# Graph network, two layers: the seven priming steps of the node tiles ahead of the first sum's tile 0

## The diff under test

The steps -7 to -1 become a phase of their own, run on TensorE, VectorE, ScalarE and GpSimd ahead of tile 0 of the first sum; the steps 0 to 13 are spread over the 20 tiles. GpSimd interleaves the first five gathers of z with the last five priming steps. Field gathers stand two steps ahead of their tile, not seven. No work is added or left out.

```diff
-        STEPS = dict(sum1=(FIRST, 14), bridge1=(14, 16), hidden=(16, 27), bridge2=(27, 29), sum2=(29, 53), bridge3=(53, END))
+        STEPS = dict(start=(FIRST, 0), sum1=(0, 14), bridge1=(14, 16), hidden=(16, 27), bridge2=(27, 29), sum2=(29, 53), bridge3=(53, END))
...
             def step(self, k):
-                node(self.fetch_fields, k + 7, FREE)
+                node(self.fetch_fields, k + 2, FREE)
                 node(self.fetch_x, k + 7)
...
-                    for t in range(NG - 1):
-                        fetch(t)
+                    if s.first:
+                        for k in range(*STEPS["start"]):
+                            nodes.step(k)
+                            if k >= 1 - NG:
+                                fetch(k + NG - 1)
+                    else:
+                        for t in range(NG - 1):
+                            fetch(t)
...
+                    if s.first:
+                        for k in range(*STEPS["start"]):
+                            nodes_scalar(act, k)
                     carry(0)
...
+                for k in range(*STEPS["start"]):
+                    nodes_vector(dve, k)
                 sums(sum1)
...
+                for k in range(*STEPS["start"]):
+                    nodes_tensor(pe, k)
                 sums(sum1)
```

## The program it belongs to

```python
# layer 0: attention over 2500 edges, then two dense layers; x and the edges' rows as float32
x = _layernorm(x + L0(x, ...))          # (10000, 512)
# layer 1: two graph convolutions and their mean with x
def _graph_conv(x, W0, W1, b, diag, edge_vals, edge_src, edge_dst):
    self_term = diag[:, None] * (x @ W0)
    msgs = edge_vals[:, None] * (x @ W1)[edge_src]
    neigh = segment_sum(msgs, edge_dst, num_segments=n)
    return relu(self_term + neigh + b)
h = _graph_conv(x, W0_1, W1_1, b1, diag, edge_vals, edge_src, edge_dst)
h = _graph_conv(h, W0_2, W1_2, b2, diag, edge_vals, edge_src, edge_dst)
x = _layernorm(x + (h + x) * 0.5)
```

## Baseline

| what | value |
|---|---|
| time, median of 3 runs | 1210.78 us (1210.43 to 1212.61) |
| the profiled execution's own time | 1206.12 us |
| its span | 1204.4 us |
| granted TensorE clock, mean | 0.944 of full speed |
| busy: PE, DVE, POOL, ACT | 1042.1, 781.1, 782.3, 544.4 us |

### Its profile

The page is one execution under the profiler, slowest core; times in us unless marked ns, Lnnn a source line. Parts: engine busy times, 40 slices in busy tenths (PEclk is TensorE's granted clock), DMA queues, the critical chain, the costliest instruction groups (busy, mean ns, idle before and its releaser), DMA issues. The chain is left out here.

```text
span 1204.4 us, 15603 instructions
## 1 busy us (share of the span) xinstructions
PE 1042.1 (87%) x4756; PEld 797.5 (66%) x4756; DVE 781.1 (65%) x1801; ACT 544.4 (45%) x914; POOL 782.3 (65%) x767
## 2 busy tenths in 40 slices
PE   4699898966499999995899979999799899999884
PEld 2487676746388878871577757777577666766663
DVE  7766666638766677623677845555567666688874
ACT  3455555722244444431344533543344445566652
POOL 5368878733777756737866656565655575588873
PEclk9799999978699999995899989999899999999998
DMA  8522222120343354216654322222434486656682
GB/s 268 179 71 61 69 78 78 44 63 3 78 88 82 79 152 145 87 53 211 190 165 149 114 76 83 86 97 66 130 115 140 165 255 215 221 176 210 221 270 88
DMA packets 91702, 154.28 MB, mean 128 GB/s; under 512 B 36562, under 2 KB 36812, under 8 KB 91370
## 3 DMA queue, kind: packets, MB, share of 16 engines
q0 software_dynamic: 37200, 79.00, 22.3%
q1 hardware_dynamic: 53056, 71.79, 17.9%
q10 hardware_dynamic: 1364, 2.50, 0.7%
HBM read 102.07 MB, written 67.95 MB: 141 GB/s over the span
## 5 line engine op out<-in xcount | busy, mean ns | idle before, releaser
L190 PE MATMUL n_mm<-w_slot_hi,n_hi 128*128 128x512 f32 (+2 forms) x276 | 114.9, 416 | 1.1 <-DVE n_lo L2197 1.1
L1592 POOL DMA_INDIRECT out<-n_s,node_of x39 | 39.9, 1023 | 108.5 <-ACT n_s L1661 69.6
L190 PE MATMUL n_mm<-w_slot_lo,n_hi 128*128 128x512 f32 (+2 forms) x276 | 109.2, 396 | 0.0
L190 PE MATMUL n_mm<-w_slot_hi,n_lo 128*128 128x512 f32 (+2 forms) x276 | 109.1, 395 | 0.0
L330 ACT ACTIVATE waste<-key_row,key_col 125x2500 bf16<-125x2500 f32 x40 | 94.7, 2368 | 5.7 <-PEq L160 5.7
L297 POOL DMA_INDIRECT order<-node_i,place_i x79 | 77.6, 982 | 24.1 <-issue 24.1
L190 PE MATMUL n_mm<-w_dense_hi,n_hi 128*128 128x512 f32 x196 | 90.1, 460 | 2.6 <-DVE n_h L1715 2.6
L190 PE MATMUL n_mm<-w_dense_lo,n_hi 128*128 128x512 f32 x196 | 78.4, 400 | 0.0
L190 PE MATMUL n_mm<-w_dense_hi,n_lo 128*128 128x512 f32 x196 | 78.1, 399 | 0.0
L1586 POOL TENSOR_TENSOR n_xs<-n_xs,half_c 128x512 f32<-128x512 f32 (+1 forms) x59 | 76.2, 1293 | 2.1 <-DMA n_xs<-in_x,node_of 0.8
L1580 POOL DMA_INDIRECT n_xs<-in_x,node_of x59 | 59.4, 1007 | 17.2 <-issue 16.8
(11 more groups left out here) (395 smaller groups left out, 3346.2 us busy)
## 6 DMA issues: line engine op xcount, KB each, us to landing
neigh<-res SPq DMA_DIRECT2D x60, 256.0 KB, 2.9
x_src<-x SPq DMA_DIRECT2D x20, 256.0 KB, 2.0
z_rows<-z SPq DMA_DIRECT2D x20, 256.0 KB, 2.8
z_rows<-res SPq DMA_DIRECT2D x20, 256.0 KB, 2.3
n_xs<-x_src SPq DMA_DIRECT2D x20, 256.0 KB, 3.2
x_mid<-n_x SPq DMA_DIRECT2D x19, 256.0 KB, 2.1
m_mid<-n_h SPq DMA_DIRECT2D x19, 256.0 KB, 2.6
n_xs<-x_mid SPq DMA_DIRECT2D x19, 256.0 KB, 2.9
```

The costliest lines, as they stand in the source:

```text
L190: last = nc.tensor.matmul(bank[0:m, :], a[:, k, 0:m], b[:, k, :], start=(n == 0), stop=(n == 3 * KC - 1))
L1592: self.pool.indirect_dma_start(out, bass.IndirectOffsetOnAxis(ap=node_of[0:m, c:c + 1], axis=0), s2[c % NS][0:m, :], None, bounds_check=se ...
```

## Measured

The kernel needs nearly the same time, 0.44% more.

The kernel after takes 1215.43 us, the kernel before, run beside it, 1210.43 us (medians of 13 runs each). The ratio is 1.0044 with a 95% interval of 1.0031 to 1.0056: slower by about 5 us (3.8 to 6.8).

A forecast was written before the change was run, and what follows sets the result against it. PE, DVE and ACT work through in-order lists, and each sum tile waits for ScalarE's carry copy from the tile before. 1210.8 - 7 - 2 + 12 gave about 1214 us; forecast 1213.5 us, range 1206 to 1219 us.

The forecast's parts named there:

- About 7 us saved: Start of the node work: first dense product near 573 us instead of 580.23 us, about 7 us earlier.
- two tiles at the low clock then take 3.0 us each: Between first carry near 567 us and first dense product near 573 us: tiles 0 and 1 take 3.0 us each.
- may give 2 us more: Early steps, paced by GpSimd's list: a further gain of 2 us, since GpSimd is further ahead.
- 2 us each, 12 us in all: Steps 0 to 13: six more back-to-back tiles stall PE for the carry and VectorE for its bias, 12 us.
- where GpSimd has idle time: GpSimd's list: gathering fields two steps ahead, not seven, shifts five field gathers to later steps with idle time.
- The way to the other side: Back-to-back tiles overlap with VectorE and ScalarE slack, costing 4 us for six: 1206 us; chance of over 0.2% faster 0.25.

## Afterwards

### Why the prediction was right, and which of its terms were off

The main cause of the measured slowdown: with the priming steps moved ahead of tile 0, six more sum tiles lie among steps 0 to 13, and five of them follow another tile with no node step between (a pair). The second tile of a pair waits for ScalarE's copy of the running total, the carry. From the first dense product of step 0 to that of step 15 (below: the steps 0 to 15) TensorE needed 123.3 us in the kernel after and 106.7 us in the kernel before. With the carry left out for those five tiles, the steps 0 to 15 took 108.9 us instead of 123.2 us, and the kernel 1204.98 us instead of 1219.58 us. Both of these kernels have the key transposes and match matrices made early, during the priming; that by itself left the steps as they were, 123.2 us against 123.3 us.

- **Direction and size.** The prediction set a gain at the start against a stall at each doubled tile and came to 1213.5 us, with 1206 to 1219 us; 1215.43 us was measured. As a difference, it forecast 3 us more; 5 us were measured (3.8 to 6.8). That the sum came so close is partly luck: it had 9 us of gain against 12 us of price, the traces show 10.0 us against 16.6 us, so a gain and a price that were both too small partly cancelled.
- **"About 7 us saved" by the earlier start: too small, 10.0 us.** From the start of the stage to the first dense product the traces show 35.5 us before and 25.6 us after. The count of GpSimd's gathers was good: its third add of the constant to x ended 17.4 us after the first key transpose (565.66 less 548.22 us); the forecast, 563 less 544.7 us, was 18.3 us. The step that was off is "two tiles at the low clock then take 3.0 us each": from tile 0's sum to the dense product it took 3.9 us (569.85 to 573.78 us) and not 6.0 us, since tile 1's sum starts 2.87 us after tile 0's and the dense product follows it after 1.06 us, without waiting for a further carry. Split up, the field gathers alone gave 6.5 us of this and the separate phase alone 3.4 us.
- **The early steps, paced by GpSimd's list, "may give 2 us more": nothing.** With the carry left out at the pairs, the first three turns, from step 0 to step 3, took 18.7 us; before, 18.9 us. GpSimd being further ahead brought nothing that can be told from that.
- **"2 us each, 12 us in all" for the doubled tiles: the mechanism right, the size too small.** The steps 0 to 15 grew by 16.6 us: 13.3 us in the five turns with a pair, 3.4 us in the two turns behind a pair that ran at a low clock, 0.8 us for the sixth tile, and 0.9 us less in the others. Two things were not in the term. The first is TensorE's clock: behind two of the five stalls it fell to 1.2 GHz and the dense product took 4.7 us instead of 2.9 us. Filler matmuls in the stalls kept the clock at 2.4 GHz, and the steps 0 to 15 took 120.5 us instead of 123.2 us (with 1216.93 us for the kernel instead of 1219.58 us). The second is the length of the stall: the prediction took the chain from one tile to the next at the low clock and made it shorter by the faster matmuls. It had read that ScalarE is behind at that moment, but gave this no time of its own. ScalarE reaches the copy only after the two normalisations of the step before, and so the sums of tiles 10 and 11 started 3.2 us apart (628.70 and 631.91 us) in the kernel after, those of the other pairs 2.4 to 3.1 us; where no pair is, the next matmul starts 0.5 us after a sum (613.62 to 614.08 us before). The sixth tile is no pair at all: it stands between steps 12 and 13, where before there was none, and adds 0.8 us (7.35 us instead of 6.55 us).
- **The field gathers put off to steps "where GpSimd has idle time": right, and understated.** Nothing was lost by it, and its gain stood unnamed within the 7 us: in the kernel before, that line alone took the time from 1209.59 to 1202.82 us. It is the better part of the change; with the separate phase alone the kernel took 1221.84 us.
- **The way to the other side**, a kernel of 1206 us, had the doubled tiles hidden in slack of VectorE and ScalarE, at about 0.7 us for each of six tiles. That slack does not exist: with the carry the steps took 14.3 us more than without it. Its price for a tile alone was near: without the carry a turn with a pair took 0.9 us more than one with a single tile (8.2 against 7.3 us).

The Trainium skill, "TensorE: Matmul & The Clock Gate", section "HAM oscillation — how this bites in real kernels", tells of a kernel in which waits between stretches of compute bring the clock down, so that the next stretch starts slow. This case's trace agrees: in the kernel after the granted clock was 0.57 and 0.54 behind two of the waits at pairs and 1.00 behind a third one, and in the kernel with filler matmuls it was 1.00 behind the first two as well.

What stays open: with the five carries left out, the time from step 15 to the end was 519.9 us, where the other kernels have 517.4 to 518.0 us; no cause is shown for these 2 us. Nor is it shown how much of the 14.3 us is TensorE's wait, and how much VectorE's wait for the same carry or the time of the five copies in ScalarE's list.

### What to carry to other kernels

When engines run in-order lists that share a serial chain, spread the links of the chain evenly among the other work: a link that directly follows another pays the whole round trip through the slowest list (here 2.4 to 3.3 us more for the turn), while the one link added with a step on either side cost 0.8 us. Moving a prologue ahead also packs what it was interleaved with; count what moves closer together, not only what starts earlier. And when a phase is paced by a queue of gathers, look first for entries that nobody needs yet: postponing five of them made this kernel 6.8 us faster (1209.59 to 1202.82 us), while restructuring the phase cost time.

### What the runs showed of the hardware

TensorE's clock can fall within a dense stretch behind a wait that is quite short. With the key transposes and match matrices made early, TensorE waited 2.4, 1.7, 2.5, 1.5 and 2.0 us at the five pairs; behind the two waits of 2.4 and 2.5 us its matmuls ran at 1.2 GHz (granted clock 0.53 and 0.51 over the next 3.6 and 3.5 us), behind the others the granted clock was 1.00. In the kernel after, where a key transpose of 0.3 us stands within four of the five waits, the clock fell behind 1.8 us (1.51 and 0.28 us) and 1.9 us (0.99 and 0.88 us), and it stayed at 1.00 behind the fifth, 1.75 us in one piece:

```profile
586.66 0.32 PE L2284 MATMUL dst_keys<-ident,dkey 126*126 126x126 f32 x1 [1.51 <-DVE dst_match L2158]
587.26 1.09 PE L2294 MATMUL dst_sum<-g_pair,dst_match 126*126 126x512 f32 x2 [0.28 <-ACT g_pair L2053]
...
668.55 1.09 PE L2294 MATMUL dst_sum<-g_pair,dst_match 126*126 126x512 f32 x2 [1.75 <-ACT g_pair L2053]
```

In each kernel it was the two longest waits, but 2.0 us did not lower the clock in the one kernel and 1.8 us did in the other, so the length of the wait alone does not settle it; what else does is not shown. Fourteen matmuls whose results are never used, in each of the five waits, kept the clock at 2.4 GHz behind all of them, and the steps 0 to 15 were 2.7 us shorter for it.
